# Two-layer transformer on one core: another opening, another place for the residual sums, and earlier turns of the other batch in heads 30 and 31

## What was changed

The opening: gain, bias and the three head biases come in one small DMA in place of five, behind two tiles of x on ScalarE's queue; the load of the second weight piece goes ahead of the rotary tables. The first norm no longer stands behind the scaling of gain and bias. TensorE turns the normalised rows tile by tile. ScalarE makes the high half of the turned x from the bank, with gain and bias as its scale and bias, where it copied VectorE's result; VectorE makes the same float32 values beside it. The first projection of unit 0 takes its terms in an order in which those without the low half of x come first. Four low halves of weights (both of piece 0, the first of pieces 1 and 2) go from VectorE to GpSimd, which needs the scaled float32 half for it, from itself or from ScalarE. The third of the small norms on GpSimd goes from step 2 to step -1.

The heads: the residual sums on GpSimd (steps 8 to 15) go from between the low halves of q and k to behind them, and the low half of k is made in one instruction of 512 columns up to unit 23, where it was two of 256. In units 30 and 31 v is taken from its bank before the probabilities' high halves and not after the first. From step 25 on the other batch's work is moved: its first normalisation goes to step 26 (half of it ahead of the exponentials), the sum and the spread one step earlier, the second normalisation from step 30 to 29, the two transposes from steps 31 and 32 to 30 and 31, and the unpacking of the 4-bit codes is split over steps 28, 29 and 30 in place of 26, 29 and 30. The low half of the first piece of 4-bit weights goes from step 31 to 32.

```diff
 FIRST, OTHER = 1, 0
 RESIDUAL_STEPS = (8, 9, 10, 11, 12, 13, 14, 15)
 X0_NORM_AT = {6: (FIRST, "xa"), 11: (OTHER, "xa")}
-BYTES_AT = (23, 24, 27, 28)
+BYTES_AT = (23, 24, 25, 27)
 X0_TURN_AT = {0: 0, 1: 1}
 NORM0_ORDER = (2 + FIRST, 1, 2 + OTHER)
-LOW_HALVES_AT = {-1: ((), ((0, 1), (2, 0))), 0: (((1, 1),), ((3, 0),)), 1: (((2, 1),), ((4, 0),)), 2: (((3, 1),), ((5, 0),)),
+POOL_HALVES = ((0, 0), (1, 0), (2, 0), (0, 1))
+LOW_HALVES_AT = {0: (((1, 1),), ((3, 0),)), 1: (((2, 1),), ((4, 0),)), 2: (((3, 1),), ((5, 0),)),
                  3: (((4, 1),), ((5, 1),)), **{s: (((GROUP + i, 0),), ((GROUP + i, 1),)) for i, s in enumerate(LATE_LOWS)}}
-LOW_HALVES = ((0, 0), (1, 0)) + tuple(p for parts in LOW_HALVES_AT.values() for part in parts for p in part)
+LOW_HALVES = tuple(p for parts in LOW_HALVES_AT.values() for part in parts for p in part)
 FREED_AT = {1: (2,), 2: (3,), 3: (4,), 4: (5, 6), **{s: (GROUP + i,) for i, s in enumerate(LATE_LOWS) if i}}
 DONE = GROUP + HEADS
-POWER_AT = (DONE + 3, DONE + 7)
-UNPACKED_AT = (DONE + 4, DONE + 7)
+POWER_AT = (DONE + 3, DONE + 6)
+HALVED = DONE + 2
 MLP = 2048
 M_TILES = MLP // P
...
 
         def lows_of(u, part):
 
-            return 3 * (u - 1) + part + 1
-
-        def halves_done(j, half):
-
-            return LOW_HALVES.index((j, half)) + 1
-
-        def lows_done(j):
-
-            return max(halves_done(j, half) for half in range(2))
+            return 2 * (u - 1) + max(0, u - HALVED) + part + 1
+
+        def scaled_half(n):
+
+            rows = slice(OTHER * TPB + n % 2 * 2, OTHER * TPB + n % 2 * 2 + 2)
+            return (nrm, xa)[n // 2][:, rows, :].rearrange("p t n -> p (t n)")
+
+        def wait_low(engine, j, half):
+
+            if (j, half) in POOL_HALVES:
+                engine.wait_ge(g_wl, POOL_HALVES.index((j, half)) + 1)
+            else:
+                engine.wait_ge(d_wl, LOW_HALVES.index((j, half)) + 1)
 
         def there(u):
...
                 row = FIRST * TPB + t
                 sp.dma_start(x[:, row, :], x_tok[:, row, :]).then_inc(s_first[t], 16)
             load_w(0)
+            load_w(1)
             sp.dma_start(rope[:, :, :], ropes.rearrange("f p s -> p f s")).then_inc(s_rope, 16)
-            for dst, src in ((bias_q, bqT), (bias_k, bkT), (bias_v, bvT)):
-                sp.dma_start(dst[:, :], src).then_inc(s_small, 16)
-            load_w(1)
             load_x(OTHER)
             load_w(2)
...
                 low, high = slice(0, HALF), slice(HALF, P)
                 cos_a, sin_a, cos_b, sin_b = (turned[:, p, i, :] for i in range(4))
                 pool.wait_ge(d_rope, 2 * u + 2)
+                if u - 2 in RESIDUAL_STEPS:
+                    pool.wait_ge(g_res, RESIDUAL_STEPS.index(u - 2) + 1)
                 if u > 1:
-                    pool.wait_ge(g_qkl, lows_of(u - 1, 2))
+                    pool.wait_ge(g_qkl, lows_of(u, 0) - 1)
                 else:
                     pool.wait_ge(d_qkl, 2)
-                    pool.wait_ge(g_norm0, 2)
+                    pool.wait_ge(g_norm0, 3)
                 for w, part in enumerate((low, high)):
                     pool.tensor_tensor(rr[low, w, :], cos_a[part], sin_b[part], ALU.subtract)
...
                 pool.wait_ge(g_rot, rotations(u, 1))
                 pool.wait_ge(a_qkh, 2 * u + 1)
                 pool.tensor_tensor(qkl[:, p, 0, :], rr[:, 0, :], qkh[:, p, 0, :], ALU.subtract).then_inc(g_qkl, 1)
-                if u - 1 in RESIDUAL_STEPS:
-                    residual(RESIDUAL_STEPS.index(u - 1))
-                    pool.wait_ge(g_res, RESIDUAL_STEPS.index(u - 1) + 1)
                 if u - 1 in POWER_AT:
                     rstd_of(0, 0, "yx"[POWER_AT.index(u - 1)])
                 pool.wait_ge(a_qkh, 2 * u + 2)
-                for cols in (slice(0, S // 2), slice(S // 2, S)):
+                for cols in (slice(0, S // 2), slice(S // 2, S)) if u >= HALVED else (slice(0, S),):
                     pool.tensor_tensor(qkl[:, p, 1, cols], rr[:, 1, cols], qkh[:, p, 1, cols], ALU.subtract).then_inc(g_qkl, 1)
 
...
                 pool.wait_ge(g_var0, n + 2)
                 pool.tensor_tensor(shift0[:, i, :], less_mean0[:, b, :], rstd0[:, i, :], ALU.mult).then_inc(g_norm0, 1)
 
+            def half_low_w(n):
+
+                j, half = POOL_HALVES[n]
+                cols = slice(half * W_COLS // 2, (half + 1) * W_COLS // 2)
+                if n < 2:
+                    pool.wait_ge(s_w[j], 16)
+                    pool.tensor_scalar(scaled_half(n), stage[:, j, cols], W_SCALE, None, ALU.mult).then_inc(g_scaled, 1)
+                    pool.wait_ge(g_scaled, n + 1)
+                else:
+                    pool.wait_ge(a_scaled, n - 1)
+                pool.wait_ge(a_wh, j + 1)
+                pool.tensor_tensor(w_low(j)[:, cols], scaled_half(n), w_high(j)[:, cols], ALU.subtract).then_inc(g_wl, 1)
+
             def norms0():
 
                 pool.wait_ge(d_var0, 1)
                 pool.tensor_scalar(less_mean0[:, FIRST, :], mv0[:, :, 0], -1.0, None, ALU.mult).then_inc(g_mean0, 1)
                 pool.wait_ge(g_mean0, 1)
                 norm0(2 + FIRST, FIRST, mv0[:, :, 1], 1.0, LN_EPS)
+                pool.wait_ge(d_nrm0, TPB)
+                half_low_w(0)
+                pool.wait_ge(d_xTl, KC)
+                half_low_w(1)
                 pool.wait_ge(a_mean0, 1)
                 pool.wait_ge(a_square0, 1)
                 norm0(1, OTHER, square0[:, :], (1.0 + LN_EPS) / D, LN_EPS ** 2)
+                norm0(2 + OTHER, OTHER, square0[:, :], 1.0 / D, LN_EPS)
 
             def step(s):
                 if s == -1:
                     norms0()
-                if s == 2:
-                    norm0(2 + OTHER, OTHER, square0[:, :], 1.0 / D, LN_EPS)
-                    pool.wait_ge(g_norm0, 3)
+                if s == 0:
+                    pool.wait_ge(d_qkl, 2)
+                    half_low_w(2)
+                    half_low_w(3)
+                    pool.wait_ge(g_wl, 4)
                 if there(s + 1) and s >= 0:
                     rotate(s + 1)
                     low_qk(s + 1)
+                if s in RESIDUAL_STEPS:
+                    residual(RESIDUAL_STEPS.index(s))
 
             def scaled(j):
...
             for t in (1, 3):
                 row = FIRST * TPB + t
                 act.dma_start(x[:, row, :], x_tok[:, row, :]).then_inc(s_first[t], 16)
-            for dst, src in ((ln_g, gT), (ln_b, bT)):
-                act.dma_start(dst[:, :], src).then_inc(s_ln, 16)
+            act.dma_start(small[:, :], small_rows).then_inc(s_small, 16)
             act.wait_ge(g_const, 7)
 
...
             def normal_x0(b, what):
                 i = 1 if what == "nrm" else 2 + b
                 dst, done = (nrm, a_nrm0) if what == "nrm" else (xa, a_xa)
+                if b == OTHER:
+                    act.wait_ge(g_wl, 2 if what == "nrm" else 4)
                 act.wait_ge(g_norm0, NORM0_ORDER.index(i) + 1)
                 for t in range(TPB):
...
             table(ACT.Sqrt)
             first_std0()
             high_w(0)
-            high_xT0(FIRST)
+            act.wait_ge(d_vec, 1)
+            for c in range(KC):
+                act.wait_ge(t_xT, KC)
+                if c == 1:
+                    act.wait_ge(d_xT, 1)
+                act.activation(xTh[:, c, FIRST * S:(FIRST + 1) * S], T_bank[c][:, :], ACT.Identity,
+                               scale=ln_g[:, c:c + 1], bias=ln_b[:, c:c + 1]).then_inc(a_xTh, 1)
             high_w(1)
             other_spread0()
+            high_w(2)
+            act.wait_ge(a_square0, 1)
+            for n in (2, 3):
+                j, half = POOL_HALVES[n]
+                act.activation(scaled_half(n), stage[:, j, half * W_COLS // 2:(half + 1) * W_COLS // 2], ACT.Copy,
+                               scale=W_SCALE).then_inc(a_scaled, 1)
 
             def exp(u, q):
...
                     act.wait_ge(t_op, u - 1)
                 act.activation(oh[:, p, :], o_bank[:, :], ACT.Identity, bias=bias_v[:, h:h + 1]).then_inc(a_oh, 1)
 
+            def normal_x_pair(t0):
+                act.wait_ge(d_shift, SHIFTED.index((0, 0, "x")) + 1)
+                for t in (t0, t0 + 1):
+                    last = act.activation(nrm[:, t, :], x[:, t, :], ACT.Identity, scale=rstd[:, t:t + 1], bias=shift[:, t:t + 1])
+                if t0:
+                    last.then_inc(a_nrm, 1)
+
             def step(s):
                 if there(s - 2):
                     high_o(s - 2)
+                if s == DONE + 4:
+                    normal_pair(0)
+                if s == DONE + 7:
+                    normal_x_pair(0)
                 if there(s):
                     for q in range(TPB):
                         exp(s, q)
                 if there(s + 1):
                     high_qk(s + 1, 0)
                 if there(s):
+                    if s >= UNITS - 2:
+                        high_v(s)
                     for q in range(TPB):
                         if s == 0 and q == 2:
```

(148 more changed lines are left out.)

35 lines of the change are left out of this document (21 added, 14 removed).

## What the kernel has to compute

```python
def _layernorm(x, axis=-1, eps=1e-05): ...
# block 1: causal attention, 16 heads of 128, rotary, with a layer norm, biases and a residual of its own
x = (h - mu) * jax.lax.rsqrt(var + EPS) * ln_g + ln_b
q, k = rope(x @ wq.T + bq), rope(x @ wk.T + bk)
v = x @ wv.T + bv
attn = softmax(where(causal, -inf, einsum("bihd,bjhd->bhij", q, k) / sqrt(128)))
out = einsum("bhij,bjhd->bihd", attn, v) @ wo.T + bo + residual
# block 2: gated GELU network, hidden 2048, weights as 4-bit codes times a scale for each 32
# block 3: linear attention by running sums:  q * cumsum(k * v) / (q * cumsum(k) + eps), then W_out
# block 4: gated SiLU network, hidden 688, weights looked up by index in a table of 16
```

## Where the time went without the edit

| quantity | value |
|---|---|
| median time | 579.38 us (577.53 to 581.19) |
| profiled execution | 577.5 us, of which the span of the trace is 575.7 us |
| TensorE matmul busy | 528.9 us (92%) |
| VectorE busy | 476.2 us (83%) |
| ScalarE busy | 388.1 us (67%) |
| GpSimd busy | 384.0 us (67%) |
| granted TensorE clock, mean | 0.997 of full |
| TensorE busy in 20:30, 30:45, 45:60 us | 5.59, 10.76, 13.10 us |
| TensorE busy in 300:320, 320:340 us | 15.03, 18.07 us |

### Its profile

How to read it: one execution, slowest core, us unless ns; L and a number is a source line. 1 busy time by engine, 2 the same in 40 slices (tenths; PEclk the granted TensorE clock), 3 DMA queues, 4 the chain that set the end, 5 groups by cost and what they waited for, 6 DMA issues and landing times.

```text
span 575.7 us, 11458 instructions
## 1 busy us (share of the span) xinstructions
PE 528.9 (92%) x4176; PEld 359.2 (62%) x4176; DVE 476.2 (83%) x881; ACT 388.1 (67%) x854; POOL 384.0 (67%) x368
## 2 busy tenths in 40 slices
PE   6678999999999999999987889899999989999894
PEld 2345676666666666766665545466688778656573
DVE  5999999999999999999997886587636896867656
ACT  3875879688777787786868676666676456557221
POOL 2489898999999899888888378721314453534432
PEclk9999999999999999999999999999999999999998
DMA  8136574745554345674345424112110000000002
GB/s 265 39 87 128 121 164 96 127 101 136 83 134 88 59 82 80 180 116 70 74 75 136 116 75 146 33 57 73 38 38 2 2 1 1 1 1 2 1 2 73
DMA packets 98456, 44.63 MB, mean 78 GB/s; under 512 B 88288, under 2 KB 90720, under 8 KB 98400
## 3 DMA queue, kind: packets, MB, share of 16 engines
q1 hardware_dynamic: 97824, 43.64, 33.4%
q10 hardware_dynamic: 576, 0.26, 0.2%
HBM read 21.86 MB, written 1.05 MB: 40 GB/s over the span
## 4 chain that ended last, share of the span: by engine, by line
PE 39%; DVE 29%; POOL 15%; ACT 8%; issue 7%; DMA 1%; ACTq 0%; POOLq 0%; DVEq 0%
PE bank L1638 34%; DVE turned L1189 6%; PE bank L1811 4%; DVE parts L1212 3%; DVE nmax L1177 3%; POOL qkl L621 3%; POOL rr L565 3%; POOL rr L564 2%; DVE w_all_l L1128 2%; DVE ol L1226 2%; POOL qkl L579 2%; DVE vl L1220 1%; ACT bank L799 1%; DVE stage L1455 1%; DMA ln_b<-in_bT 1%
## 5 line engine op out<-in xcount | busy, mean ns | idle before, releaser
L1638 PE MATMUL bank<-xTh,w_all_h 128*128 128x512 f16 (+2 forms) x392 | 130.1, 332 | 14.5 <-DVE w_all_l L1128 6.3
L1638 PE MATMUL bank<-xTh,w_all_l 128*128 128x512 f16 (+2 forms) x392 | 129.8, 331 | 0.0
L1638 PE MATMUL bank<-xTl,w_all_h 128*128 128x512 f16 (+2 forms) x392 | 129.8, 331 | 0.0
L621 POOL TENSOR_TENSOR qkl<-turned,qkh 128x512 f16<-128x512 f32 (+1 forms) x44 | 55.1, 1253 | 98.8 <-ACT qkh L929 98.6
L564 POOL TENSOR_TENSOR rr<-turned 64x512 f32<-64x512 f32 x62 | 86.8, 1399 | 14.4 <-DVE turned L1189 10.5
L565 POOL TENSOR_TENSOR rr<-turned 64x512 f32<-64x512 f32 x62 | 82.1, 1325 | 3.6
L799 ACT ACTIVATE bank<-bank,nmax 128x128 f32<-128x128 f32 (+3 forms) x128 | 64.1, 501 | 28.7 <-DVE nmax L1177 27.9
L929 ACT ACTIVATE qkh<-turned 128x512 f16<-128x512 f32 (+1 forms) x44 | 27.6, 628 | 59.6 <-DVE turned L1414 59.6
L1212 DVE SCALAR_TENSOR_TENSOR parts<-bank,rscaled,parts 128x128 f16<-128x128 f32 (+3 forms) x128 | 64.0, 540 | 1.4 <-ACT parts L810 1.3
L1638 PEld LDWEIGHTS bank<-xTh,w_all_h 128*128 128x128 f16 (+1 forms) x392 | 38.3, 98 | 43.0 <-issue 11.0
L1177 DVE TENSOR_REDUCE nmax<-bank 128x1 f32<-128x128 f32 (+3 forms) x128 | 57.8, 481 | 4.3 <-PE bank L1678 2.6
(11 more groups left out here) (231 smaller groups left out, 1508.5 us busy)
## 6 DMA issues: line engine op xcount, KB each, us to landing
stage<-in_per_head SPq DMA_DIRECT2D x16, 512.0 KB, 4.1
xa<-in_codes SPq DMA_DIRECT2D x32, 128.0 KB, 2.7
stage<-in_packed SPq DMA_DIRECT2D x12, 256.0 KB, 3.0
stage<-in_scales SPq DMA_DIRECT2D x12, 256.0 KB, 3.5
pT<-parts SPq DMA_TRANSPOSE x128, 2.8
stage<-in_w1T SPq DMA_DIRECT2D x2, 512.0 KB, 3.9
rope<-in_ropes SPq DMA_DIRECT2D x1, 512.0 KB, 7.2
x<-in_x SPq DMA_DIRECT2D x1, 512.0 KB, 7.1
```

The source lines that it names most:

```text
L621: pool.tensor_tensor(il[n % 2][0:rows, :], inter[0:rows, n % 2, :], ih[n % 2][0:rows, :], ALU.subtract).then_inc(g_il, 1)
L1638: last = pe.matmul(dst, l, r, start=start and i == 0, stop=stop and i == 2, skip_group_check=skip)
```

## Timing with the edit

Faster: a run takes 1.0% less time than it did.

The changed kernel took 573.88 us (median of four executions, 573.25 to 574.24) beside 580.29 us for the kernel before in the same measurement (577.53 to 582.05): a ratio of 0.9895, with an interval of 0.9868 to 0.9922. Measured again beside other kernels it took 574.64 us (572.99 to 575.69) against 579.02 us, ratio 0.9932 (0.9906 to 0.9958). The gain is thus 6.4 us in one measurement and 4.4 in the other.

What follows compares the result with a forecast made beforehand. VectorE was taken to pace the opening, TensorE to be nearly full in the middle and waiting at the attention's end. Savings of 4, 0.5 and 2.5 us sum to 7: 579.4 - 7 = 572.4; predicted 572.5 us, range 567 to 578.

Steps and rivals of the forecast that it cites:

- the opening: Start of the kernel: about 2 us for parameter wait and shorter chain, about 3 for weight halves, less 1; sum 4 us.
- the middle: Middle heads: TensorE has little idle time, so residual sums behind k's low halves, halved no more, bring about 0.5 us.
- the end: End of the attention: v ahead of the probabilities and the other batch turned earlier bring 2.5 of 6.7 us of waits.
- The first step: Before the first head: removing the 3.15 us parameter wait and VectorE's 0.69 and 2.35 us weight halves saves time.
- the step before: From the first norm to 60 us: the opening's 4 us saving lasts until TensorE is full, then should stay saved.
- The prediction's objection: End of the attention: VectorE's total stays the same and it is full up to 300 us; 2.5 of 6.7 us counted.
- The way to the other side: Heads 28 to 31 each grow about 1.5 us, GpSimd's weight work delays head 1, and the kernel ends at 581 us.

Runs made afterwards that it cites:

- the kernel with only the tail changed: Kernel before with only the last heads' edits (other batch's norm, turns and unpacking earlier; v ahead of the probabilities in units 30 and 31): 576.62 us, ratio 0.9960.
- the middle alone: Kernel before with only the residual sums behind the low halves and k's low half in one 512-column instruction up to unit 23: 576.78 us, ratio 0.9960.

## Afterwards

### Why the prediction was right in its total, and wrong in its terms

The forecast was 572.5 us with a range of 567 to 578, faster by over 1% likelier than not; 573.9 us were measured, and 574.6 the second time (gains of 6.4 and 4.4 us). The total was built of 4 us for the opening, 0.5 for the middle and 2.5 for the end. Built and measured alone, the opening brought 0.27% (1.6 us), the middle 0.40% (2.3 us) and the end 0.40% (2.3 us), each with an interval of about 1 us to either side; these ratios multiply to 0.9893, and the whole change gave 0.9895 and 0.9932. One term was 2.4 us too large and another 1.8 us too small. That the total came out so near is luck.

The main cause of the gain is that two stretches of the attention in which GpSimd or VectorE, and not TensorE, set the length of a round (the time from one head to the next) were shortened, by 2.3 us each, while the opening kept 1.6 us.

**The opening was taken too large (4 us, measured 1.6).** The first step held: with the small parameter tile off the path and four low halves of weights moved from VectorE to GpSimd, the first head's row sums are ready 3.7 us earlier. The prediction took what is won at the first head as saved, since TensorE is full from 60 us on. From the fourth head (59.6 us) on the lead does stay; with the opening alone it is 1.07 us there and 0.86 us 28 heads later. What failed is the step before: only 1.4 of the 3.7 us reach the fourth head (2.3 of 4.2 in a second profile). Two things took them. GpSimd makes the weight halves ahead of its rotation of the second head, which starts 1.0 us after its data are there. The prediction counted 3 us for taking the weight halves off VectorE, less 1 us for GpSimd's new work; against a kernel that differs only in leaving them on VectorE they gave 1.3 us at the first head and cost 0.5 us from the fourth on, though that kernel was the slower one in the median (579.7 us; the two openings' ratios are 1.0006 and 0.9973), which stays open. Then two VectorE instructions of the third head grew from 0.68 and 0.68 us to 1.25 and 1.74 us, because in the shifted schedule GpSimd's rotation runs beside them and not a small norm; the fourth head gave 1.05 us of that back. Besides, before the first head, the turns of the first rows now wait 0.9 us for the matmuls of zeros at the start, which end at 8.4 us while the rows are there at 7.5.

**The middle was taken too small (0.5 us, measured 2.3).** The prediction read that TensorE has little idle time and concluded that little can be won there. But a head takes 8.7 us where it has no residual sum, and 9.3 us on average in the kernel before where it has one (seven rounds in 64.96 us), with GpSimd waiting only 1.1 us in 90: GpSimd's round, and not TensorE's work, set the pace of eight heads, and TensorE's idle time was spread thin. With the sums behind both low halves and one instruction in place of two the seven rounds take 62.51 us, and TensorE is busy for 88.66 us of 90 in place of 87.17. Either of the two edits alone gave nothing measurable (ratios 1.0002 and 0.9991, both with intervals that hold one). Another part comes from the accident of the opening: with the single instruction one weight half of the fourth head takes 0.68 us in place of 1.75, which the opening brings as well, so that the whole change has it only once. In the traces 0.5 to 1.2 us of the middle's lead are lost again before the end of the attention; why stays open.

**The end had the right size (2.5 us, measured 2.3), half for the wrong reason.** v taken from its bank ahead of the probabilities in the last two heads, which was to end TensorE's wait of 2.8 us for v, changed nothing by itself (ratio 1.0001, 0.9985 to 1.0018): the wait fell to 0.9 us, and others grew in its place. What gained, by subtraction, is the spread of the other batch's norms, turns and unpacking: VectorE had filled one round of 10.53 us, and the same three rounds now take 27.18 us in place of 28.71. The prediction's objection, that VectorE's total stays the same (it is 61.7 us before and 61.3 after over the last seven rounds), was true and beside the point, since rounds differ in what limits them.

**The way to the other side didn't come.** Heads 28 to 31 were feared to grow by 1.5 us each. The rounds that end with heads 28, 29 and 31 became shorter, by 0.2, 2.1 and 0.2 us, and that of head 30 grew by 0.2; the round of head 27 grew by 0.8. GpSimd's new weight work did delay the second head, but by less than the opening had won.

### What to carry to other kernels

A busy TensorE in a window of twenty microseconds does not say that it sets the pace: compare the length of a round with and without the extra piece of work, engine by engine, and even out the rounds. A lead won at the start of a software pipeline is not yet saved; follow one instruction that runs once in each round through both traces, and see at which round the lead is lost. Before taking a wait away, look for what runs beside it: here a DMA and a fallen clock were in parallel, and taking away either or both gave nothing (574.3 to 575.0 us, where the changed kernel took 573.9 and 574.6).

### What the runs showed of the hardware

The same VectorE instruction (128x512, two inputs in SBUF) took 0.68 us or 1.74 us, by what GpSimd did at that time; a shift of the schedule by 2 us changed the length of a head's round by more than 1 us in either direction.

The passage to block 2 differs from execution to execution. TensorE's granted clock falls from 2.4 to 1.2 GHz there in some of them: in the changed kernel it had idled for 2.1 us just before, and the windows 314:316 and 316:318 have a granted clock of 0.56 and 0.58. Idling alone does not decide it, since the kernel with only the tail changed idled for 2.1 us at the same place, and its clock stayed at 1.00 in 315:320 and 320:325. The last four transposes by DMA of the attention land in 2.3 to 5.5 us: in 2.3 to 3.2 us where the loads of the next codes and scales (four of 256 KB) stand behind them, in 2.5 to 5.5 us where these stand ahead.

The clock goes with a part of the 4 us over which the kernel before ranges from one execution to the next. Of its 31 executions beside the three parts, the 15 with a mean granted clock of 0.995 or more took 578.3 us in the median, and the eight below 0.993 took 580.1. Its profiled execution, 577.5 us at 0.997, is one of the fastest. This would explain why the middle alone, level with it at the end of their profiles, is 2.2 us faster in the median; no run tried it.

Sixteen matmuls of zeros at the start took 5.0, 5.6 and 6.5 us in three executions. A single one took 0.38 us at the shortest and 0.63 at the longest, and the slow ones made up more of the sixteen in the longer cases, though the rows give a granted clock of 1.00 for all of that stretch.
